# Router logits of a mixture of experts: router weights stationary, tokens streaming, then transposed back

## What was changed

The logits are computed transposed: the router's 128 x 8 weights are stationary and 512 tokens stream, for each of 4 batches, into 8 partitions of four PSUM banks that the expert tiles use later. ScalarE copies the four pieces to 8 partitions of `wall`, the SBUF tile of the expert weights. After the up projections of tile 0, TensorE transposes the pieces, 128 tokens at a time, to the place and form that `LG` had. The loads of the expert weights now wait for these transposes.

```diff
+        rows_ps = [TH[0:N_EXP, :], Y[0:N_EXP, 0, :], Y[0:N_EXP, 1, :], UG[0:N_EXP, 1, 1, :]]
+        logit_rows = wall[0:N_EXP, 0:NT * P]
...
                 e.dma_start(owner, core.arrays["l1_dump"]).then_inc(blank_in, 16)
+                e.wait_ge(lg_ready, 1)
                 for x in range(N_EXP):
                     e.dma_start(wall[:, x * E_COLS:(x + 1) * E_COLS], src_w[x]).then_inc(wall_in, 16)
...
-                for t in range(NT):
+                for b in range(B):
                     for k in range(KD):
-                        mm = e.matmul(LG[:, t, :], XTf[:, k, t * P:(t + 1) * P], core.raw[:, k * N_EXP:(k + 1) * N_EXP],
+                        mm = e.matmul(rows_ps[b], core.raw[:, k * N_EXP:(k + 1) * N_EXP], XTf[:, k, b * S:(b + 1) * S],
                                       start=(k == 0), stop=(k == KD - 1))
-                mm.then_inc(lg_ready, 1)
+                    mm.then_inc(row_ready, 1)
...
                         ups(n, offs.get(n))
+                    if n == 0:
+                        e.wait_ge(row_done, B)
+                        for t in range(NT):
+                            mm = e.transpose(LG[:, t, :], logit_rows[:, t * P:(t + 1) * P], core.ident[0:N_EXP, 0:N_EXP])
+                        mm.then_inc(lg_ready, 1)
...
             @block.scalar
             def _(e):
+                for b in range(B):
+                    e.wait_ge(row_ready, b + 1)
+                    e.activation(logit_rows[:, b * S:(b + 1) * S], rows_ps[b], ACT.Copy).then_inc(row_done, 1)
```

More of the change, by code:

```diff
@@ L1286, in moe_phase @@
         wall_in = ph.sem("wall_in")
+        row_ready = ph.sem("row_ready")
+        row_done = ph.sem("row_done")
         lg_ready = ph.sem("lg_ready")
```

## The computation

```python
def _silu_mul(gu):
    d = gu.shape[-1] // 2
    return jax.nn.silu(gu[..., :d]) * gu[..., d:]
base_y = _silu_mul(x @ base_gate_up) @ base_down
probs = jax.nn.softmax((xf @ gate_w).astype(jnp.float32), axis=-1)   # xf: 2048 x 256, gate_w: 256 x 8
w, idx = jax.lax.top_k(probs, K)                                     # K = 2
w = (w / w.sum(axis=-1, keepdims=True)).astype(x.dtype)
comb = jnp.zeros((n, n_exp), x.dtype).at[jnp.arange(n)[:, None], idx].add(w)
for e in range(n_exp):
    y = _silu_mul(xf @ expert_gate_up[e]) @ expert_down[e]
    out = out + comb[:, e:e + 1] * y
return out.reshape(b, s, h) + base_y
```

## Baseline

| | us |
|---|---|
| median of 3 runs | 1906.2 (1904.95 to 1908.39) |
| profiled execution | 1907.21 |
| span of the profiled execution | 1906.0 |
| TensorE busy in the span | 1670.2 |
| VectorE busy | 1299.0 |
| ScalarE busy | 917.1 |
| GpSimd busy | 459.1 |
| mixture phase, first matmul to last block's down projection | 715.6 to about 1056 |

### Its profile

How to read it: one execution, slowest core, us unless ns; L and a number is a source line. 1 busy time by engine, 2 the same in 40 slices (tenths; PEclk the granted TensorE clock), 3 DMA queues, 4 the chain that set the end, 5 groups by cost and what they waited for, 6 DMA issues and landing times. The chain is left out here.

```text
span 1906.0 us, 29265 instructions
## 1 busy us (share of the span) xinstructions
PE 1670.2 (88%) x9846; PEld 1080.2 (57%) x9846; DVE 1299.0 (68%) x2445; ACT 917.1 (48%) x2021; POOL 459.1 (24%) x714
## 2 busy tenths in 40 slices
PE   6899999995997889999999379899879958868997
PEld 5344444444886777656666264344458836648886
DVE  4899999957665673566655468899764425655676
ACT  2477878764542342223333246677643346733221
POOL 1210000004140121772222352000041363441001
PEclk9799999997998898999999697999989979985999
DMA  6231111111000009342121234322100049931000
GB/s 204 54 99 40 34 34 42 34 37 50 1 1 9 1 34 356 125 53 79 62 64 46 90 128 103 94 59 59 64 26 1 1 54 93 91 36 65 12 15 20
DMA packets 141374, 117.65 MB, mean 62 GB/s; under 512 B 90458, under 2 KB 111978, under 8 KB 139308
## 3 DMA queue, kind: packets, MB, share of 16 engines
q1 hardware_dynamic: 130284, 94.25, 19.9%
q0 software_dynamic: 10944, 21.54, 4.7%
HBM read 74.44 MB, written 41.29 MB: 61 GB/s over the span
## 5 line engine op out<-in xcount | busy, mean ns | idle before, releaser
L632 DVE TENSOR_REDUCE l_MX_s<-l0a_SM 128x2 f32<-128x1024 f32 x256 | 303.6, 1221 | 20.0 <-PE l0a_SM L621 19.6
L698 ACT ACTIVATE l0a_PT<-l0a_ST 128x512 f32<-128x512 f32 x512 | 271.7, 603 | 91.2 <-PE l0a_ST L690 91.1
L698 ACT ACTIVATE l2a_PT<-l2a_ST 128x512 f32<-128x512 f32 x256 | 137.6, 600 | 64.1 <-PE l2a_ST L690 63.2
L632 DVE TENSOR_REDUCE l2x_MX_s<-l2a_SM 128x2 f32<-128x1024 f32 x128 | 150.7, 1220 | 22.6 <-PE l2a_SM L621 22.5
L690 PE MATMUL l0a_ST<-l_QA_s,l_KA_s 50*128 50x512 f32 x512 | 145.6, 431 | 0.6 <-ACT l0a_PT L698 0.6
L1428 PE MATMUL l1e_UG<-l1e_wall_s,l1e_XTb_s 128*128 x312 | 140.5, 593 | 0.5 <-ACT l1e_XTb_s L1513 0.5
L711 PE MATMUL l0a_PV<-l0a_PT,l_VA_s 128*32 128x512 f32 x1024 | 138.0, 610 | 3.0 <-ACT l0a_PT L698 0.4
L621 PE MATMUL l0a_SM<-l_KA_s,l_QA_s 48*128 48x512 f32 x512 | 135.6, 492 | 5.3 <-DVE l_MX_s L632 4.5
L1521 DVE TENSOR_TENSOR l1e_H_s<-l1e_SU_s,l1e_UG 128x512 f32<-128x512 f32 x55 | 37.8, 687 | 125.1 <-PE l1e_UG L1428 125.1
L690 PEld LDWEIGHTS l0a_ST<-l_QA_s,l_KA_s 50*128 50x128 f32 x512 | 70.1, 189 | 75.6 <-ACT l0a_PT L698 40.2
L621 PEld LDWEIGHTS l0a_SM<-l_KA_s,l_QA_s 48*128 48x128 f32 x512 | 52.9, 191 | 91.7 <-issue 53.9
(11 more groups left out here) (497 smaller groups left out, 4322.5 us busy)
## 6 DMA issues: line engine op xcount, KB each, us to landing
l1e_wall_s<-l_w SPq DMA_DIRECT2D x8, 1536.0 KB, 18.9
l_QA_s<-l_Qs SPq DMA_DIRECT2D x64, 96.0 KB, 2.3
l_KA_s<-l_Ks SPq DMA_DIRECT2D x128, 48.0 KB
l2x_QA_s<-l_Qs SPq DMA_DIRECT2D x192, 32.0 KB, 1.8
l_gathered<-l1e_zero_s SPq DMA_DIRECT2D x1, 4992.0 KB, 17.3
l1e_Xg_s<-l_gathered SPq DMA_DIRECT2D x39, 128.0 KB, 2.1
l_O_s<-l_results SPq DMA_DIRECT2D x16, 256.0 KB, 3.3
l2x_KA_s<-l_Ks SPq DMA_DIRECT2D x64, 64.0 KB, 1.9
```

Of the source, the lines that this page charges most:

```text
L632: e.tensor_reduce(to, SM[:, number["max", u, i] % 2], AXX, ALU.max).then_inc(mx_done, 1)
L698: e.activation(PT[:, (u * NS + s) % 4, a, :], ST[:, n % 3, :], ACT.Exp).then_inc(exp_done, 1)
```

## A guess before measuring

TensorE was taken to set the pace, slowed by its clock: 5.0 + 1.7 - 2.0 = 4.7 us gained, with the routing chain following at 4.3 us. Expected gain 4 us: 1902.2 us, range 1899.5 to 1907.5.

## Measured

Run time stayed within half a per cent, down by 0.43%.

| | before | changed |
|---|---|---|
| median, us | 1908.2 (8 runs, 1905.0 to 1912.2) | 1899.7 (8 runs, 1894.0 to 1903.5) |
| ratio | | 0.9957, 95% interval 0.994 to 0.9973 |
| span of the profiled execution, us | 1906.0 | 1895.1 |
| mean granted clock | 0.928 | 0.933 |

The kernel became 0.43% faster; the interval, times 1908.2, makes that 5 to 11 us. 4 us had been forecast.

A forecast was written before the change was run, and what follows sets the result against it.

The forecast's parts named there:

- The logits would take 8.6 us instead of 13.65: TensorE at the router's logits: 16 records of 512 columns, four at 0.85 us and twelve at 0.43, gaining 5.0 us.
- The first tile would gain 1.7 us: First expert tile's eight records on TensorE, behind the logits: at the full clock they take 3.4 instead of 5.1 us.
- The 16 added transposes would cost 2.0 us: The small transposes of the logits added on TensorE: some 0.12 us each, 2.0 us against the gain.
- The routing chain would limit the gain to 4.3 us: VectorE's second product moves from 740.64 to about 736.4 us; TensorE meets that 4.3 us gain at its next transpose.
- The wait of the expert weights' loads would cost nothing: Loads were issued only at 733.33 us, behind the queue's other loads; their new wait is met by then.
- Scatters and gathers would follow by the same amount: Scatters and gathers behind the routing chain: earlier by the same amount as VectorE's second product, 4.3 us.
- 4 us in all: Whole kernel: expected gain of 4 us, predicted 1902.2 us; chance of being faster by over 0.2% put at 0.46.
- The other way that the forecast had named: Eight stationary columns don't raise the clock: logits 13.7 us, transposes add 3 to 4, kernel 1910 us; slower given 0.10.

## Afterwards

### Why the prediction held in its direction and fell short in its size

**The main cause.** The change makes the kernel faster because the router's logits take 8.7 us instead of 13.65. Before, 64 records each streamed 8 columns behind a load of 128 stationary columns, at a granted clock of 0.50 (1.2 GHz) throughout. Now 8192 columns stream past 8 stationary ones, and the clock is up (1.00, 2.4 GHz) after 3.6 us. Two kernels show that it is the form of the matmuls, by way of the clock, and not the count of instructions. With the same 8192 columns cut into 64 records the logits took 8.7 us as well. With the old records kept and only moved behind the first tile, where the clock had risen, they took 8.65 us, but the clock fell back to 0.50 within them and the next tile took 5.4 us instead of 3.6; at the first of the matmuls that count each expert's tokens, behind the next tiles, that kernel was 3.2 us ahead where the change is 5.4 us ahead. The old records were not slow in themselves: at the full clock 37 of them ran in 3.90 us, so all 64 would take 6.7 us by that rate, an estimate. The Trainium skill, page "TensorE: Matmul & The Clock Gate", section "What's actually happening", says that the gate follows how busy the array has recently been. The traces add a limit to that reading: PE counts as busy for 13.58 of 13.60 us in the old logits, and the clock stays at 0.50. By the same section of the Trainium skill the rise is a matter of time and not of a number of matmuls; by that, long and short records should raise it about equally soon. The traces agree: the clock was up 3.6 us after the first record of 512 columns and, with records of 128, 3.4 us after the first.

**The logits would take 8.6 us instead of 13.65.** Held: 8.66.

**The first tile would gain 1.7 us, as its clock is up.** Held nearly: the first two tiles together took 8.63 us from start to start before and take 7.16 us now, without the transposes between them, a gain of 1.5.

**The 16 added transposes would cost 2.0 us.** This is the term of the sum that was mis-sized. They take 1.08 us, 0.067 us each. The price had come from counting matmuls that load 128 partitions by 128 columns, 0.114 us a record; the small transposes load 8 by 128. With that the logits are in place 13.4 us after the phase's first matmul instead of the 14.1 us reckoned, and the routing chain is sooner too.

**The routing chain would limit the gain to 4.3 us.** The chain is VectorE's and ScalarE's work on the logits, which VectorE does ahead of the second product that TensorE transposes. That it moves earlier held, and by more than forecast: the exponential no longer stands behind the first tile's SiLU and comes 5.1 us earlier (19.2 to 14.1 us after the phase's first matmul), the second product 5.1 us (25.0 to 20.0). That it sets the gain fell. TensorE does not wait for the product: it was busy for all 6.00 us around that place, the product ended 0.14 us before its transposes started, and in the kernel before 0.45 us before them, a slack that the forecast left out. So TensorE's gain is its own sum, 5.0 + 1.5 - 1.1 = 5.4 us, and that is what the first counting matmul shows.

**The wait of the expert weights' loads would cost nothing.** Held. The loads are issued 17.95 us after the phase's first matmul (17.7 us in the kernel before), the transposes are done after 13.4 us. With the rows in other buffers and the wait gone, the loads were issued at 17.95 us again and the kernel ran at 0.9968 of the kernel before, inside the interval of the change.

**Scatters and gathers would follow by the same amount.** This held for the scatters and fell for the gathers. GpSimd's first scatter starts 31.2 us after the phase's first matmul instead of 36.6, 5.4 us earlier like TensorE. The first gathered rows are used 6.5 us earlier, as TensorE waits 0.5 us for them and not 1.6. In two traces of the kernel before that wait was 1.6 and 3.4 us, with the row matmuls done twice 1.2 us, and in the four traces whose routing was done earlier 0.5 us or none. So the wait goes with a late start of the routing in these traces, though not in proportion, and its loss brings about 1 us on top. Why the rows land later there is not shown; the program's transfers are the same in number and size.

**4 us in all.** The change is about twice that, and its 1899.7 us lie just inside the low end of the forecast range. The traces show 5.4 us at the head of the phase and 1.1 us at the first gathers. At the end of the phase 6.3 us are left, as behind the first gathers TensorE waited 1.1 us with the change and 0.8 us before. Time at the head does pass on: 6.8 us of added row matmuls made the phase 7.8 us longer in a trace. The measured 8.5 us, between medians, is 2 us more. No cause in the change was found for that part. The third layer's attention, the same code in every kernel, took 234.4 to 240.8 us in seven traces, with the change 236.1 and before 239.9; the two kernels that do the same as the change at the head of the phase had 239.4 and 239.2, and totals 0.32% and 0.27% under the kernel before, 5 to 6 us. All three intervals hold 5.4 and 6.3 us. Whether a part of the attention's spread is tied to when it starts stays open.

### What to carry to other kernels

When a small matrix meets many tokens, make the small one stationary and stream the tokens: here it was worth 5.0 us of 13.65 in the logits alone, and transposing 8 rows of 2048 values back cost 1.1 us. Look at the granted clock beside the busy time of a stretch of small matmuls, for the next stretch pays too: the first 3.8 us behind the old logits ran at 0.54. Moving such a stretch to where the clock is up was worth less here (3.2 us against 5.4), as it didn't keep it up. Before you call a chain of other engines the limit, look for the wait at the place where it would stand; a wait of the right name can belong to another place, as the 1.1 us here, more than 100 us later.

### What the runs showed of the hardware

- Records that stream 8 columns behind a load of 128 stationary ones ran at the full clock for 3.9 us after a dense stretch (0.105 us each); the window behind that was granted 0.85 and the next one 0.50, with PE busy without a gap.
- Matmuls with 8 stationary columns raised the clock as those with 128 did: it was up 3.6 us after the first of them with 512 streamed columns and 3.4 us with 128, and with 128 stationary columns, where tile 0 comes first, the window that begins 3.5 us in is at 0.95. The other way that the forecast had named, that they don't raise it, fell.
- A load of 8 stationary columns takes 0.09 us at the full clock, one of 128 columns 0.19 us; a transpose of 8 partitions by 128 costs 0.067 us in a row of sixteen.
- A VectorE instruction that takes 0.49 us elsewhere lasted 9.63 us beside an 8.86 us addition of GpSimd. The same stood in six of the seven traces (9.6 to 10.0 us), and in these TensorE waited 1.1 to 2.0 us for a product behind it; in the seventh it was 6.44 us, without a wait.
- One span of unchanged code differs between executions by as much as this change brings in its own phase (6.3 us): the third layer's attention by 6.4 us over seven traces. Read a change of this size from the distances inside its own phase.
